# Two GpSimd subtractions and additions issued later, and one output projection issued earlier, in a two-batch macaron block

**Profiler page.** The page is one execution under the profiler, slowest core; times in us unless marked ns, Lnnn a source line. Parts: engine busy times, 40 slices in busy tenths (PEclk is TensorE's granted clock), DMA queues, the critical chain, the costliest instruction groups (busy, mean ns, idle before and its releaser), DMA issues.

```text
span 200.8 us, 3048 instructions
## 1 busy us (share of the span) xinstructions
PE 185.2 (92%) x1007; PEld 128.7 (64%) x1014; DVE 156.2 (78%) x370; ACT 113.4 (56%) x201; POOL 63.8 (32%) x91
## 2 busy tenths in 40 slices
PE   7869799989899998999999999999999868999994
PEld 2336348843443997878448898898957335884393
DVE  3798887998859979999446998558857798678943
ACT  2348698649598323357547242637954857646500
POOL 3815545361136320830450202373002591220000
DMA  6998870000000000000000000000000000002002
GB/s 170 305 236 179 279 297 3 2 0 3 0 0 0 2 5 0 0 0 0 0 3 0 0 3 0 2 0 2 3 0 0 0 0 0 3 7 99 0 3 104
DMA packets 4352, 8.59 MB, mean 43 GB/s; under 512 B 497, under 2 KB 2673, under 8 KB 4081
## 3 DMA queue, kind: packets, MB, share of 16 engines
q1 hardware_dynamic: 3328, 6.16, 8.5%
q0 software_dynamic: 720, 2.16, 5.6%
q10 hardware_dynamic: 288, 0.08, 0.2%
HBM read 9.51 MB, written 1.05 MB: 53 GB/s over the span
## 4 chain that ended last, share of the span: by engine, by line
PE 56%; DVE 25%; issue 9%; ACT 7%; DMA 2%; POOL 0%; DVEq 0%; ACTq 0%
PE bank L1291 14%; PE bank L1364 11%; PE bank L1304 7%; PE bank L1349 6%; PE bank L1421 6%; PE bank L1335 4%; PE bank L1375 4%; DVE mixed L900 3%; PE bank L1261 3%; DVE stats L807 3%; DVE inner L900 2%; PE bank L1387 2%; ACT sig_bf L600 2%; DMA X<-in_x 2%; DVE normed L832 1%
## 5 line engine op out<-in xcount | busy, mean ns | idle before, releaser
L1304 PE MATMUL bank<-actT_bf,expert_gu 128*128 128x512 bf16 x169 | 42.0, 380 | 5.2 <-DVE e_inv L908 1.8
L1304 PEld LDWEIGHTS bank<-actT_bf,expert_gu 128*128 128x128 bf16 x176 | 15.3, 97 | 27.8 <-DVE inner L900 4.6
L600 ACT ACTIVATE sig_bf<-bank 128x512 bf16<-128x512 f32 x44 | 26.1, 595 | 9.7 <-PE bank L1304 6.2
L370 POOL TENSOR_TENSOR rstd<-var_eps,minus_half 128x2 f32<-128x2 f32 x16 | 12.5, 781 | 27.9 <-DVE var_eps L824 26.0
L1421 PE MATMUL bank<-val_hi,silu_hi 128*128 128x256 f32 x64 | 18.5, 289 | 0.5 <-DVE silu_lo L1028 0.5
L1421 PE MATMUL bank<-val_lo,silu_hi 128*128 128x256 f32 x64 | 18.1, 283 | 0.0
L1421 PE MATMUL bank<-val_hi,silu_lo 128*128 128x256 f32 x64 | 18.1, 283 | 0.0
L900 DVE TENSOR_TENSOR mixed<-sig_bf,bank 128x512 bf16<-128x512 bf16 x22 | 14.9, 683 | 3.1 <-ACT sig_bf L600 3.0
L900 DVE TENSOR_TENSOR inner<-sig_bf,bank 128x512 bf16<-128x512 bf16 x22 | 14.8, 683 | 3.2 <-ACT sig_bf L600 3.2
L1019 DVE TENSOR_TENSOR inner<-inner,bank 128x512 f32<-128x512 f32 x16 | 10.3, 682 | 6.0 <-ACT inner L666 6.0
L666 ACT ACTIVATE inner<-bank 128x512 f32<-128x512 f32 x16 | 9.0, 599 | 10.2 <-PE bank L1291 8.6
(11 more groups left out here) (129 smaller groups left out, 434.4 us busy)
## 6 DMA issues: line engine op xcount, KB each, us to landing
expert_gu<-in_expert_gu POOLq DMA_DIRECT2D x3, 384.0 KB, 7.2
X<-in_key SPq DMA_DIRECT2D x1, 1024.0 KB, 5.0
val_stage<-in_val SPq DMA_DIRECT2D x1, 1024.0 KB, 7.5
result<-X SPq DMA_DIRECT2D x3, 256.0 KB, 2.2
expert_down<-in_expert_down POOLq DMA_DIRECT2D x1, 704.0 KB, 10.0
X<-in_x SPq DMA_DIRECT2D x2, 256.0 KB, 3.2
X<-in_x SPq DMA_DIRECT2D x1, 512.0 KB, 8.4
kv_w<-in_rkv SPq DMA_DIRECT2D x1, 512.0 KB, 7.2
```

The costliest lines, as they stand in the source:

```text
L370: g.tensor_tensor(rstd[:, q, 0, tiles], var_eps[:, q, 0, tiles], minus_half[:, tiles], ALU.pow).then_inc(rstd_ready, 1)
L600: a(sig_bf[:, n % 2, :], ring_bank(n, 0)[:, :], ACT.Sigmoid).then_inc(act_read_ring, 1)
L1304: last = mm(ring_bank(n, side)[:, :], expert_gu[:, c, side, k, :], actT_bf[:, j % 2, k, :], start=(k == 0), stop=(k == KH - 1))
```

**Starting point.**

| | before |
|---|---|
| median of three executions | 202.81 us |
| the profiled execution's own time | 202.62 us |
| span of its trace | 200.8 us |
| TensorE matmuls busy | 185.2 us (92%) |
| VectorE busy | 156.2 us (78%) |
| ScalarE busy | 113.4 us (56%) |
| GpSimd busy | 63.8 us (32%) |
| chain that ended last, by engine | TensorE 56%, VectorE 25%, issue 9%, ScalarE 7% |

**Task.**

```python
x = x + 0.5 * ffn(norm(x))
x = x + rwkv(norm(x))
x = x + 0.5 * ffn(norm(x))

# ffn: a shared expert in f32, and 8 experts of width 176 in bf16, top 2 by a router
shared = (sigmoid(x @ gate.T) * (x @ up.T)) @ down.T
comb   = top-2 softmax weights of (x @ router.T), 0 elsewhere
routed = sum_e comb[:, e] * ((sigmoid(x @ wg[e].T) * (x @ wu[e].T)) @ wd[e].T)
out    = x + shared + routed

# rwkv: h = layernorm(x), hh = h shifted by one token
k, v, r = (h * m + hh * (1 - m)) @ W.T          # a mix m and a W for each
b = exp(min(first + k + 1e38, 0)) ; wkv = b * v / b   # what the first-step form comes to
x = x + (sigmoid(r) * wkv) @ Wo.T
kk = mix(layernorm(x)) @ Wkey.T
x = x + sigmoid(mix(layernorm(x)) @ Wcr.T) * (silu(kk) @ Wval.T)
```

**Modification.** On GpSimd, the remainder of the main shared product of pass 1, `split_shared(1, 1)` (128x512), is issued after the wait for batch 0's six mixed inputs instead of right after `split_shared(1, 0)`. `add_x1(0)` (128x1024, adds X1 to X2 for batch 0) is issued after `r_over_b(1)`, behind a new wait for batch 1's rwkv product. On TensorE, `project_out(0)` comes after expert chunks 8 and 9 of pass 1, and chunk 10 behind it. VectorE's list follows: both halves of `rwkv_part(0)` come first, then chunks 8 and 9, and chunk 10 after `add_time_mix(0, 1)`. ScalarE's list is the same. No work is added or removed.

```diff
@@ gpsimd
             split_shared(1, 0)
-            split_shared(1, 1)
             pool.wait_ge(comb_ready, 2)
             split_key_weights(1)
             inv_std(2)
             pool.wait_ge(mixed_ready, 3 * KH)
+            split_shared(1, 1)
             split_value_weights(0)
             split_value_weights(1)
             r_over_b(0)
...
             split_key_weights(3)
-            add_x1(0)
             inv_std(4)
             pool.wait_ge(mixed_ready, 6 * KH)
             split_value_weights(2)
             split_value_weights(3)
             r_over_b(1)
+            pool.wait_ge(rwkv_ready, 2 * KH)
+            add_x1(0)
             inv_std(5)
@@ vector
             wkv_part(0, [1])
-            rwkv_part(0, [0])
-            expert(1, 8)
-            rwkv_part(0, [1])
-            experts(1, 9, EC)
+            rwkv_part(0)
+            experts(1, 8, 10)
             times_comb(1, 5, 8)
             add_time_mix(0, 0)
             add_time_mix(0, 1)
+            expert(1, 10)
             times_comb(1, 8, EC)
@@ tensor
             rkv(2, 0)
-            experts(1, 8, EC)
+            experts(1, 8, 10)
             project_out(0)
+            expert(1, 10)
             down_shared(1)
```

**Estimate beforehand.** TensorE was taken as the bound with short gaps, VectorE ending the wait in most. Gains of 0.1 and 0.6 less a loss of 0.3 took 0.4 us off 202.81: 202.4 us, range 201.5 to 203.1.

**After the run.** The kernel needs nearly the same time, 0.48% less.

The kernel after took 201.96 us (median of 18 executions, 201.89 to 202.42) where the kernel before, on the same chip, took 202.75 us (18 executions). The ratio is 0.9952, with a 95% interval of 0.9935 to 0.9969: faster by half a per cent. The profiled execution's span went from 200.8 to 200.1 us at an unchanged granted clock of 1.0.

A forecast was written before the change was run, and what follows sets the result against it.

The forecast's parts named there:

- First term: At the last down product: VectorE gets 0.8 us back, but TensorE, without a gap, bounds it; gain below 0.1 us.
- Second term: Before the projection: TensorE idles 0.3 us for the gated product, where the third chunk filled the time; loss 0.3 us.
- Third term: Around the first value product: VectorE gets 2.1 us back, TensorE's 0.50 us wait closes; TensorE keeps about 0.6 us.
- The way that it could have ended slower: Ahead of the projection: the moved subtraction holds up VectorE's k part; 1.0 us lost there would give 203.4 us.

**Why the prediction was right in direction and half in size.**

**The main cause.** The kernel became faster because one GpSimd addition of 128x1024 no longer holds up a two-element operation of VectorE. That operation took 2.24 us beside the addition and 0.17 us without it. With the addition moved alone, the kernel took 202.25 us against 202.82 (ratio 0.9966), and the time on TensorE from the transposes for batch 0's channel mix to the r product of batch 1 fell from 21.07 to 20.35 us. The full change took 201.96 us against 202.75, ratio 0.9952 (0.9935 to 0.9969).

**The sum.** The prediction was 202.4 us, 0.4 less than before, made of three terms: less than 0.1 for the subtraction, 0.6 for the addition, and 0.3 lost by the projection. All three signs were right. In the trace the terms are 0.25, 0.73 and 0.27, together 0.25 + 0.73 - 0.27 = 0.71 us; timed, the medians differ by 0.8 us and the ratio says 0.97 (0.6 to 1.3). So the time fell inside the range, but the expected gain was only about half of the measured one, and two terms were too small: of the 0.31 us between 0.4 and 0.71, 0.15 lie in the first, 0.13 in the third and 0.03 in the projection's. The rest, between 0.71 in the trace and the 0.8 or more of the timed executions, is assigned to no place.

**First term, the subtraction: mis-sized.** The step was that VectorE's 0.8 us would be worth less than 0.1, as TensorE, without a gap, ends the last down product at 41.1 us whatever VectorE does. That is where most of it went: with the subtraction moved alone, VectorE waited 0.41 us for that product. But the part measured 0.25 us (from the first down product to the r product, 14.99 to 14.74 us; timed ratio 0.9987). The step that failed is the one that TensorE has no gap: it had a wait for VectorE ahead of that product. It transposes the expert weights (comb) between two down products, and these transposes began at 39.50 us in the trace of before, just when VectorE's 0.69 us of comb that began at 38.75 had ended, and the trace gives the loading of their weights a wait of 0.27 us for it. From the first down product to the transposes went 3.77 us before and 3.61 with the subtraction moved: 0.16 us. The other 0.09 came at the end of the last down product: before, VectorE was still busy with the statistics of the other half and began on the product 0.13 us after it had ended (41.22 against 41.09); with the subtraction moved it began 0.04 us after (41.30 against 41.26).

**Second term, the projection: right in size, by luck in part.** The prediction was that TensorE would idle 0.3 us before the projection, waiting for the gated product, where the third expert chunk had filled that time before. The size came out: with the projection moved alone the kernel took 203.27 us against 202.82 (ratio 1.0021, 1.0009 to 1.0033), and the time from the r product of batch 0 to the transposes for the channel mix rose from 22.61 to 22.88 us. But the projection waited longer than that, 0.56 us in the trace, and the third chunk had not filled the time before. Counted from starts, with expert products 0.22 us apart where nothing holds them, TensorE lost 64.27 - 63.32 - 0.22 = 0.73 us ahead of the projection in the kernel after (63.32 is the start of the second chunk's last product). Before the change it lost 64.36 - 63.90 - 0.22 = 0.24 us inside the third chunk, which waited for VectorE to read a bank, and 65.01 - 64.58 - 0.22 = 0.21 us before the projection, which waited for the gated product then too (64.58 is the chunk's last product, 0.22 after 64.36). So 0.45 us of waits became 0.73. The prediction took two chunks to end at 64.0, two thirds of the way through a row that had the 0.24 us wait in it; they end near 63.85, the last of their products being at 63.47 and 0.38 us long. It also counted nothing for the waits before the change. The two errors, 0.73 - 0.3 = 0.43 us and 0.45 us, nearly cancelled. The projection itself began 0.59 us earlier relative to the r product of batch 0 (14.29 us before, 13.70 after), and nothing was won by it: the transposes for the channel mix come behind all three chunks, the projection and two down products in TensorE's list.

**Third term, the addition: right in mechanism, mis-sized by 0.13 us.** VectorE got 2.07 us back (2.24 - 0.17), and TensorE, which was busy with key products meanwhile, could use 0.73. VectorE itself spent 1.14 us of what it got back on new waits for ScalarE (0.25, 0.69 and 0.20 us), where the trace shows it waiting for nothing before. The r product of batch 1 waits for VectorE's mixes in both kernels (0.28 us before, 0.29 after), so it came earlier by as much as the mixes did. The idle time that the trace gives at the first value product, 0.50 us, is less than that wait was worth. It is counted from the modelled end of a key product, 0.40 us after its start, while key products without a wait follow each other every 0.23 us. From the last key product to the first value product went 87.27 - 86.37 = 0.90 us before and 86.73 - 86.51 = 0.22 after: 0.68 us. The rest of the 0.73 lies almost all between the first value product and the r product of batch 1 (7.13 us before, 7.07 after).

**Why the small operation was slow.** When the addition was cut into four instructions at its old place, the two-element operation took 0.58 us instead of 2.24, the time to the end of the first quarter, though GpSimd was busy for 2.84 us without a break. The kernel took 201.97 us against 202.68 (ratio 0.9961), so cutting the addition gave the same as moving it. What holds VectorE is thus the one GpSimd instruction that is running, and not GpSimd's load. The Trainium skill, SBUF — State Buffer, section "SBUF: two separate sides", has this as an exclusive lock on a pair of ports that VectorE and GpSimd share, held for the whole instruction, which a VectorE operation in a two-port mode wants, and also one with two inputs in SBUF if the GpSimd instruction reads SBUF, as these do; the trace agrees on the hold, with 2.24 us behind an instruction of 2.42, 0.58 behind a quarter, and 0.97 us for a 32-element product of two SBUF tensors behind a subtraction of 1.27. The two-element operation has one input; that it ran in a two-port mode is not shown by any run.

**The way that it could have ended slower** was that the moved subtraction, now ahead of two others on GpSimd, would hold up VectorE's k part and with it the projection. It didn't: the k part, at 56.94 us in the trace of after, ran beside GpSimd's work (55.63 to 58.13) in 0.75 us, as it did before at 57.08, where that work had ended at 57.04. It reads PSUM and one per-partition scalar. Nor did the addition do harm at its new place, where VectorE's products read one input from PSUM and took the same 1.28 us for two beside 0.98 us of it.

**Left open.** The change without the projection's part took 201.98 us (ratio 0.9951), and the full change 201.96 and 201.90 (0.9952 and 0.9957), each against its own executions of the kernel before. These intervals overlap, so it isn't shown by timed executions that leaving the projection where it was makes the full change faster; the 0.27 us stand on the traces and on the part alone. Another hold was left as it was: the first half of batch 0's gated product (62.77 us in the trace of before) took 0.94 us, where the second took 0.68, while a GpSimd multiplication ran until 63.16. It stands ahead of the projection in both kernels, and whether moving or cutting that multiplication would bring the projection forward was not tested.

**What to carry to other kernels.**

Look for VectorE operations of a few elements that take as long as a GpSimd instruction beside them; then move that instruction beside VectorE operations that it doesn't slow (here products with one input in PSUM), or cut it into pieces, which here gave the same. Price what comes back by the next thing that each engine waits for, not by the time freed: 2.07 us freed were worth 0.73, and 0.78 were worth 0.25. Where a product waits for its input, leave the work that can go ahead of it where it is. Take what a wait costs from the spacing of starts, before and after, since the idle time in the trace counts from modelled ends, and look for waits inside a row that sums up many products: twice here TensorE was taken to have no gap where it had one.

**What the runs showed of the hardware that was not expected.**

Four GpSimd additions of 128x256 took 2.84 us where one of 128x1024 took 2.42, so cutting it cost GpSimd 0.42 us, and the VectorE operation got in near the end of the first of them (82.35 us, where the four ran from 81.58 to 84.42) although they followed each other without a break.
